# Rows of 512 bytes, two message banks and new orders in a two-layer graph kernel

## The chip, the core and the metric

The kernel runs on one core of a Trainium2 chip. The core has a matrix engine (TensorE, PE in the profile; its weight loads are PEld), a vector engine (VectorE, DVE), an activation engine (ScalarE, ACT), a general engine (GpSimd, POOL) and a queue engine (SyncE, SP). 16 DMA engines move data between HBM and the on-chip memory. The metric is the device time of one execution in microseconds, the median over runs.

## The reference

There are 50,000 nodes of 128 features and 12,500 edges, sorted by destination. Two message layers follow one another, each behind a layer norm and added to its input:

```python
h = jnp.maximum(_layernorm(x, axis=-1), 0.0)
x = x + _L0_gnn_ref(h, Ws, bs, edge_index, edge_type_5)
h = jnp.maximum(_layernorm(x, axis=-1), 0.0)
x = x + _L1_gnn_ref(h, edge_index, edge_type_16, ...)
```

The first layer takes, for each relation, the mean over the edges into a node of a linear map of the source's row; the output is cut to the first 128 columns. The second applies this twice, with layer norm and leaky ReLU behind each:

```python
W = jnp.einsum('rb,bio->rio', comp, weight)      # 16 relations from 8 bases
m = xW[src, et] * norm[seg][:, None]             # norm: 1 / count of (relation, dst)
out = jax.ops.segment_sum(m, dst, num_segments=N) + x @ root + bias
```

## The kernel before

**Tiles.** The edges are cut into NG = 25 groups of GE = 500, each of TG = 4 tiles of P = 125. Work on edge rows lies either as rows (125 partitions, 4 × 128 values) or turned (128 feature partitions, 500 edges). All 50,000 nodes also pass through a dense path: 100 items of 500 nodes, each in three thirds of six or seven steps (X, Y and Z in the order tables), so that three items are under way at a time. The dense items are spread over the stages P, A and B as filling.

**Stages.** After a prologue (0 to 50 us) stage P (50 to 304 us) counts the edges per relation and node and stores, on POOL, which row of the edge table belongs to a node. Stage A (304 to 885) computes the first layer for each group and stores, per group, the rows `ne` and `ne2` in table `tab1`, `ye` in `tab2`, `x1e` in `x1_dram` (these are SP's stores in pass_a), two dense outputs `outr` and the turned rows `fo` in `own_dram`. Stage B (918 to 1287) is the first half of the second layer, with dense items; it reads the sources' rows from `tab1` and stores `ye` in `tab2`. Stage C (1324 to 1717) is the second half, without dense items; it reads from `tab2`, adds the row `x1b`, loaded from `x1_dram`, and scatters the result into the output by destination.

**Orders.** In each stage every engine runs through the same written list of steps per group (ORDER_P, ORDER_A, ORDER_B, ORDER_C) and executes those that are its own, so an engine's order in a stage is the list's. In B and C the steps of the message path of group i+1 (M, N) stand among those of group i's own rows (U). Steps N: PE turns the four gathered tiles (N0), ACT brings them to `fe` or `te` (N1), DVE makes the leaky ReLU in C (N2). Steps M: at the odd numbers 1, 3, 5, 7 DVE multiplies `fe` with two rows of coefficients (`scaled`, L1369), and from 3 to 10 PE multiplies one basis each into the bank E1 (L1046, eight matmuls that accumulate). At M11 DVE sums along the edges with a scan, which carries the last column to the next group (`agg`, `carry`, L1375 and L1378). Steps U: PE multiplies the own rows with the root (U0, L1054, bank E2), DVE adds own, bias and scan (U1, `msg`, L1384), PE turns that back to rows in E2 (U2, L910), ACT takes squares and a root (U3), DVE makes `ye` (U4), PE turns it (U5), ACT applies gain and bias (U6), DVE the leaky ReLU (U7, `fo`), and in C PE turns it back (U8) and DVE adds it to `x1b` (U9, L1398). I0 is POOL's gather for group i+2 (a copy of the indices, then four indirect DMAs, L657). In C POOL runs the gather for i+2 and then the scatter of i (L683, L688). Of the dense steps, DVE's zd (leaky ReLU, L1174) waits for ACT's affine step fd (L743), and that for a turn on PE.

**Rows.** The views of a group's rows for DMA are made by one helper, in which partition p holds the four consecutive edges 4p to 4p+3:

```python
def rows_of(t, r0, i):
    return t[bass.ds(i * GE + r0, GE), :].rearrange("(p t) f -> p t f", p=P)
```

So a partition's 2048 bytes are one piece in HBM. Turned data stand in the order of edges, hence matmuls whose output is in tiles write through a strided view (`in_tiles`) and turns back to rows read their columns with a stride of four (`by_edge`). The steps with DMA on SP wait in the order of pass_a, pass_b and pass_c; loads of x and of coefficients are on ACT's queue.

## Time and profile before

| | |
|---|---|
| median of 3 runs | 1733.41 us (1731.3 to 1743.46) |
| profiled execution | 1739.24 us, span 1737.3 us, mean granted PE clock 0.866 |
| busy: PE, DVE, POOL, ACT | 1283.1, 1221.7, 982.3, 949.1 us |
| DMA queues q1 (SP), q10 (ACT), q0 (POOL) | 22.1%, 20.5%, 8.5% of 16 engines |
| read from and written to HBM | 198.40 MB, 77.85 MB |

Two kinds of views follow. Sums over a stretch (busy time, groups of instructions by line, waits, queues) say how full an engine is and what it waited for; single rows with a start time show the order of things. "Idle before" is the time in which the engine stood still ahead of the instructions of a group, put down to what ended last. A share of DMA is that of all 16 engines.

### The profile page before, as it was taken

Reading aid. Unit: us, or ns where it says so; the run is one execution under the profiler, and the core shown is the slowest. Engines: PE = TensorE matmul, PEld = TensorE weight load, DVE = VectorE, ACT = ScalarE, POOL = GpSimd, SP = SyncE. Lnnn points to the kernel's source line nnn. Section 1 sums busy time; section 2 is a strip of 40 time slices with the busy share of each in tenths; the row PEclk is TensorE's granted clock in tenths of the full one; section 3 lists DMA queues with packets and bytes.
Section 4 is the critical chain, followed back from the end, with each engine's and each line's share of the span. In section 5 each row is a group of like instructions: output and inputs, shape, how many; then the busy total and the mean of one; then the engine's idle time right before and its main releaser. Section 6 shows DMA issues by size and latency. Waiting matters only on the chain. (4 is left out here: it accounts for less than half of the span.)

```text
span 1737.3 us, 25789 instructions
## 1 busy us (share of the span) xinstructions
PE 1283.1 (74%) x5891; PEld 911.6 (52%) x5891; DVE 1221.7 (70%) x3210; ACT 949.1 (55%) x3701; POOL 982.3 (57%) x888
## 2 busy tenths in 40 slices
PE   2877778677777677677758999999967667767674
PEld 1767667466666566566635555555543333333332
DVE  5777776777777687777738888888855465565563
ACT  1666665688888788888835655656531111111111
POOL 6454555677766676666334334443314677676774
PEclk9788886688888788888869999999987898998997
DMA  4344443454444445454356666666754556565451
GB/s 109 72 98 98 93 101 93 107 149 143 147 150 146 142 152 148 143 159 143 121 172 222 238 230 222 228 240 238 233 193 138 173 186 196 170 194 195 159 196 37
DMA packets 134468, 276.89 MB, mean 159 GB/s; under 512 B 46359, under 2 KB 76774, under 8 KB 128024
## 3 DMA queue, kind: packets, MB, share of 16 engines
q1 hardware_dynamic: 68344, 117.21, 22.1%
q10 hardware_dynamic: 19680, 126.98, 20.5%
q0 software_dynamic: 46400, 32.22, 8.5%
q8 instruction: 16, 0.26, 0.1%
q14 instruction: 28, 0.23, 0.0%
HBM read 198.40 MB, written 77.85 MB: 159 GB/s over the span
## 5 line engine op out<-in xcount | busy, mean ns | idle before, releaser
L1046 PE MATMUL bank<-scaled,wt 128*128 128x500 f32 x800 | 406.6, 635 | 74.6 <-DVE scaled L1369 74.4
L904 PE MATMUL bank<-ident,nd 125*128 125x125 f32 x1200 | 235.3, 335 | 207.2 <-DVE nd L1169 182.3
L657 POOL DMA_INDIRECT gat<-tab,nowidx x200 | 290.7, 1454 | 91.3 <-POOL nowidx L545 45.6
L539 POOL DMA_INDIRECT gat<-in_x,nowidx x200 | 253.0, 1265 | 140.2 <-DVE x1e L1330 87.2
L904 PEld LDWEIGHTS bank<-ident,nd 125*128 125x128 f32 x1200 | 170.7, 174 | 274.4 <-DVE nd L1169 123.0
L722 ACT ACTIVATE sq_d<-bank 125x128 bf16<-125x128 f32 x800 | 208.7, 275 | 150.6 <-PE bank L921 132.7
L1046 PEld LDWEIGHTS bank<-scaled,wt 128*128 128x128 f32 x800 | 148.6, 206 | 229.5 <-issue 124.8
L1369 DVE TENSOR_TENSOR scaled<-fe,coefb 128x1000 f32<-128x1000 f32 x200 | 233.4, 1194 | 33.8 <-ACT fe L738 17.2
L1174 DVE SCALAR_TENSOR_TENSOR zd<-fd 128x500 f32<-128x500 f32 x200 | 134.8, 674 | 110.6 <-ACT fd L743 110.6
L731 ACT ACTIVATE nd<-xin,mv_d 125x128 f32<-125x128 f32 x400 | 164.0, 483 | 72.0 <-DVE mv_d L1164 72.0
L743 ACT ACTIVATE fd<-bank,ln 128x500 f32<-128x500 f32 x200 | 152.0, 760 | 77.7 <-PE bank L904 75.6
L722 ACT ACTIVATE sq_e<-bank 125x128 bf16<-125x128 f32 x300 | 77.4, 268 | 188.7 <-PE bank L910 184.4
L688 POOL DMA_INDIRECT out<-x1b,nowout x100 | 127.0, 1270 | 93.8 <-issue 85.9
L583 POOL DMA_INDIRECT node_row<-nowrow x100 | 136.7, 1367 | 51.2 <-issue 33.7
L722 ACT ACTIVATION_READ_ACCUMULATOR sq_d<-bank 125x1 f32 x800 | 165.4, 207 | 0.0
L743 ACT ACTIVATE te<-bank,ln 128x500 f32<-128x500 f32 x75 | 57.2, 762 | 193.0 <-PE bank L904 193.0
L545 POOL COPY nowidx<-sidx 125x4 int32 (+1 forms) x50 | 15.1, 302 | 244.0 <-PE bank L904 166.6
L600 POOL DMA_INDIRECT rowsrc<-node_row,nowsrc x100 | 124.9, 1249 | 33.8 <-issue 24.2
L1169 DVE TENSOR_TENSOR nd<-bank,mv_d 125x512 f32<-125x512 f32 x200 | 138.3, 692 | 6.9
L921 PEld LDWEIGHTS bank<-wt,zd 128*125 128x125 f32 x800 | 137.9, 242 | 5.8
L921 PE MATMUL bank<-wt,zd 128*125 128x128 f32 x800 | 134.3, 324 | 0.0
L915 PE MATMUL bank<-bias,onesb 96*125 96x512 bf16 x225 | 105.9, 471 | 19.5 <-DVE bsum L1226 16.8
(144 smaller groups left out, 2306.5 us busy)
## 6 DMA issues: line engine op xcount, KB each, us to landing
coefb<-coef_dram ACTq DMA_DIRECT2D x50, 2000.0 KB, 8.2
out<-outr SPq DMA_DIRECT2D x100, 250.0 KB
xin<-in_x ACTq DMA_DIRECT2D x96, 250.0 KB
tab<-ne SPq DMA_DIRECT2D x50, 250.0 KB
tab<-ye SPq DMA_DIRECT2D x50, 250.0 KB
own_dram<-fo SPq DMA_DIRECT2D x50, 250.0 KB, 7.4
own<-own_dram SPq DMA_DIRECT2D x50, 250.0 KB, 5.8
dstb<-in_dst_ext SPq DMA_DIRECT2D x25, 250.5 KB, 5.0
```

Source lines behind the costliest of these rows:

```text
L539: pool.indirect_dma_start(out=gat[:, q, j, :], out_offset=None, in_=x, in_offset=bass.IndirectOffsetOnAxis(ap=nowidx[:, q, j:j + 1], axis= ...
L583: pool.indirect_dma_start(out=node_row, out_offset=bass.IndirectOffsetOnAxis(ap=nowrow[:, q, j:j + 1], axis=0), in_=nowrow[:, q, TG + j:TG ...
L657: pool.indirect_dma_start(out=gat[:, q, j, :], out_offset=None, in_=tab, in_offset=bass.IndirectOffsetOnAxis(ap=nowidx[:, q, j:j + 1], axi ...
L722: t = nc.scalar.activation(sq[:, j, :], b[0:P, j * D:(j + 1) * D], ACT.Square, accum_out=mv[:, j, SUM:SUM + 1])
L731: t = nc.scalar.activation(dst[:, j, :], rows[:, j, :], ACT.Identity, bias=mv[:, j, SHIFT:SHIFT + 1], scale=mv[:, j, INV:INV + 1])
L743: nc.scalar.activation(dst, src_, ACT.Identity, bias=ln[:, 2 * l + 1:2 * l + 2], scale=ln[:, 2 * l:2 * l + 1]).then_inc(done, 1)
L904: t = nc.tensor.transpose(b[:, j * P:(j + 1) * P], rows[:, j, :], ident[0:P, 0:P])
L921: t = nc.tensor.matmul(o, cols[:, e], wt[:, l, 0, :], start=False, stop=last and more is None)
L1046: nc.tensor.matmul(in_tiles(E1[:, 0:GE]), wt[:, l, 1 + b, :], tiles(scaled[:, b % NS, :]), start=(b == 0), stop=(b == B1 - 1)).then_inc(m_ ...
L1169: v.tensor_tensor(dst[:, :, :], rows4(b), mv[:, :, INV:INV + 1].to_broadcast([P, TG, D]), ALU.mult).then_inc(done, 1)
L1174: v.scalar_tensor_tensor(dst, t_, SLOPE, t_, ALU.mult, ALU.max).then_inc(done, 1)
L1369: v.tensor_tensor(scaled[:, b % NS:b % NS + PAIR, :], fe[:, q, :].unsqueeze(1).to_broadcast([128, PAIR, GE]), coefb[:, q, b:b + PAIR, :], ...
```

## The change

1. `rows_of` gives partition p the edges p, p+125, p+250, p+375 of the group: each partition's transfer is four pieces of 512 bytes. This holds for the stores of `ne`, `ne2`, `ye` (A and B) and `x1e` and the load of `x1b`. Rows and turned data are then in one order, and the strided views `in_tiles`, `tiles` and `by_edge` fall away, also in the counting matmuls of P (L971).
2. The indices are loaded as 100 rows of 125, turned by three transposes instead of 12, with DVE steps over fewer elements for each partition.
3. The messages accumulate in two banks by turns (E1, E3), own rows in bank 6, turns of gathered rows in bank 7. The scan becomes the step V0 of group i itself, one iteration later than M11 stood. Waits on reuse name what these banks need. Turns N of group i+2 come in iteration i in B too.
4. Gathers run three groups ahead, with three ahead of the loop; in C gather i+3 and scatter i follow the order's I0 and O0, the scatter's indices have two buffers and its semaphore is split in two. The load of own rows waits for the own matmul instead of the turn.
5. ORDER_B and ORDER_C are new.

```diff
 def rows_of(t, r0, i):
-    return t[bass.ds(i * GE + r0, GE), :].rearrange("(p t) f -> p t f", p=P)
+    return t[bass.ds(i * GE + r0, GE), :].rearrange("(t p) f -> p t f", p=P)
...
-coef_bank = bank[6]
+coef_bank = own_bank = bank[6]
+turn_bank = bank[7]
+msg_bank = [E1, E3]
...
-ORDER_B = steps_in("X0 Z0 N0 N1 X1 Z1 U0 U1 M0 Y0 M1 Z2 U2 M2 M3 U3 Y1 M4 U4 M5 M6 I0 M7 Y2 X2 M8 Z3 X3 "
-                   "U5 Y3 Z4 Y4 X4 M9 U6 M10 X5 Z5 U7 Y5 M11 Z6 X6")
-ORDER_C = steps_in("M0 M1 U0 U1 M2 M3 U2 U3 M4 U4 M5 M6 U5 M7 U6 U7 M8 U8 N0 N1 M9 U9 N2 M10 M11")
+ORDER_B = steps_in("Z0 X0 U0 I0 X1 Z2 N0 M1 Y0 Z1 V0 X2 U1 Z3 M3 U2 M4 Y1 Z4 M5 U4 Y2 Z5 Y4 U3 N1 M6 "
+                   "M7 U5 Y3 X4 X3 Z6 Y5 U6 M8 X5 M9 M10 X6 U7")
+ORDER_C = steps_in("I0 U0 M1 V0 U1 M3 U3 M4 U6 U2 M5 N1 N0 M6 U4 U5 M7 M8 U8 U7 M9 O0 N2 M10 U9")
...
-                    reuse(sp, st_out, 16 * TG * i)
+                    reuse(sp, st_out[1 - q], 16 * TG * (k + q))
...
                 for x_ in ORDER_B:
-                    if x_[0] == "I" and ahead2(i, k, q):
-                        gather_m(tab1, *ahead2(i, k, q), 0)
+                    if x_[0] == "I" and ahead3(i, k, q):
+                        gather_m(tab1, *ahead3(i, k, q), 0)
...
-                if type(i) is not int or i < NG - 2:
-                    gather_m(tab2, i + 2, k + 1, q, 1)
-                scatter(i, q)
+                for x_ in ORDER_C:
+                    if x_[0] == "I" and ahead3(i, k, q):
+                        gather_m(tab2, *ahead3(i, k, q), 1)
+                    elif x_[0] == "O":
+                        scatter(i, k, q)
...
-                c = (m * TG + j) * 32
-                t = nc.tensor.transpose(E1[0:P, c:c + NG], turn[:, m, j:GE:TG], ident[0:NG, 0:NG])
+                t = nc.tensor.transpose(E1[0:P, m * 128:m * 128 + NT], turn[:, m, :],
+                                        ident[0:NT, 0:NT])
...
-                                                 prodc[:, t_:GE:TG], take[:, :], start=True, stop=True)
+                                                 prodc[:, t_ * P:(t_ + 1) * P], take[:, :], start=True, stop=True)
...
-                        reuse(pe, m_agg, m)
+                        reuse(pe, m_agg, m if l and type(i) is int and i == 0 else m - 1)
...
-                        nc.tensor.matmul(in_tiles(E1[:, 0:GE]), wt[:, l, 1 + b, :], tiles(scaled[:, b % NS, :]),
+                        nc.tensor.matmul(msg_bank[q][:, 0:GE], wt[:, l, 1 + b, :], scaled[:, b % NS, :],
...
-                    reuse(pe, m_out if l else m_tt, i)
-                    nc.tensor.matmul(in_tiles(E2[:, 0:GE]), wt[:, l, 0, :], tiles(own[:, q, :]), start=True, stop=True
+                    reuse(pe, m_sum, n - 1)
+                    nc.tensor.matmul(own_bank[:, 0:GE], wt[:, l, 0, :], own[:, q, :], start=True, stop=True
...
-                    turn_back(E2, total, by_edge=True).then_inc(m_y, 1)
+                    reuse(pe, m_out if l else m_tt, i)
+                    turn_back(E2, total).then_inc(m_y, 1)
```

Where the instructions stand now is seen at three places. On DVE in an iteration of B, before: the dense zd steps, the leaky step `fo` and, behind them, the scan (`agg`) of the group whose last message matmul PE has just ended.

```order
L1174 SCALAR_TENSOR_TENSOR zd2<-fd2 128x500 [waits d_t2]
L1174 SCALAR_TENSOR_TENSOR zd<-fd1 128x500 [waits d_t]
L1174 SCALAR_TENSOR_TENSOR fo<-te2 128x500 [waits m_tt,st_z]
L1373 REGISTER_ALU
L266 REGISTER_ALU [waits m_mm]
L1375 ISA [waits carried]
L1375 SCALAR_TENSOR_TENSOR agg<-cont,carry,bank3 128x500
L1378 COPY carry<-agg 128x1 [waits m_agg]
L266 ISA [waits d_back]
L1201 TENSOR_TENSOR outr<-xin,bank2 125x512 [waits d_st0]
```

After, in the same stage: the scan of group i (L1372) with one scaled pair of the next group (L1364) ahead of it and one behind it, and the total (`msg`) close behind.

```order
L1364 TENSOR_TENSOR scaled<-fe,coefb 128x1000 [waits m_mm]
L1153 RECIPROCAL mv_d2<-mv_d2 125x4 [waits d_sd2]
L1164 TENSOR_TENSOR nd2<-bank1,mv_d2 125x512 [waits d_rs2]
L271 REGISTER_ALU [waits m_mm]
L1372 ISA [waits carried]
L1372 SCALAR_TENSOR_TENSOR agg<-cont,carry,bank3 128x500
L1375 COPY carry<-agg 128x1 [waits m_agg]
L1152 REGISTER_ALU
L1153 RECIPROCAL mv_d<-mv_d 125x4 [waits d_sd]
L1154 ISA
L1159 SCALAR_TENSOR_TENSOR mv_d<-mv_d 125x4 [waits d_rs]
L1381 SCALAR_TENSOR_TENSOR msg<-bank6,bcol,agg 128x500 [waits m_own]
```

The scan has moved from the end of an iteration to its first third, and it reads bank 3 or 5 by turns.

On PE in B, before: the turn of the gathered tiles (`gat`), the own matmul, a dense turn, the turn of the message back to rows, and the first message matmuls of the next group behind a wait for the scan (m_agg).

```order
L266 REGISTER_ALU [waits g_s1]
L904 MATMUL bank3<-ident,gat 128x125 [waits m_agg]
L904 MATMUL bank3<-ident,gat 128x125 x3
L1052 ISA
L1054 MATMUL bank4<-own,wt 128x4x125 [waits m_tt,ld_e0]
L904 MATMUL bank2<-ident,nd2 128x125 [waits d_out,d_yn2]
L904 MATMUL bank2<-ident,nd2 128x125 x3
L910 MATMUL bank4<-ident,msg 125x128 [waits m_sum]
L910 MATMUL bank4<-ident,msg 125x128 x3
L1045 ISA [waits m_agg,dve_const]
L1046 MATMUL bank3<-scaled,wt 128x4x125 [waits m_sc] x2
```

After: the own matmul in bank 6 with a wait for the previous total (m_sum), the turn of gathered tiles in bank 7, one message matmul, and then the turn of the message.

```order
L1047 MATMUL bank6<-own,wt 128x500 [waits m_sum,ld_e0]
L902 MATMUL bank2<-ident,nd2 128x125 [waits d_out,d_yn2]
L902 MATMUL bank2<-ident,nd2 128x125 x3
L1029 ISA
L271 REGISTER_ALU [waits g_s0]
L902 MATMUL bank7<-ident,gat 128x125 [waits m_g]
L902 MATMUL bank7<-ident,gat 128x125 x3
L1038 ISA [waits m_agg,dve_const]
L1039 MATMUL bank5<-scaled,wt 128x500 [waits m_sc]
L907 MATMUL bank4<-ident,msg 125x128 [waits m_tt,m_sum]
L907 MATMUL bank4<-ident,msg 125x128 x3
```

The message matmuls write 500 columns in one piece where they wrote 4 × 125, and the wait m_agg is now for the scan two groups back.

On POOL in the loop of C, before: the gather into the buffer that was turned last in m_gT0, and the scatter behind one common semaphore.

```order
L545 ISA [waits slots_ready,m_gT0]
L545 COPY nowidx<-sidx 125x4
L270 ISA
L657 DMA gat<-tab2,nowidx 125x128 [waits now_ready,idx_split]
L657 DMA gat<-tab2,nowidx 125x128 x3
L266 REGISTER_ALU
L270 ISA [waits st_out]
L683 ISA [waits slots_ready]
L683 COPY nowout<-tidx 125x4
L688 DMA out<-x1b,nowout 50000x128 [waits m_out,out_now,slots_ready]
L688 DMA out<-x1b,nowout 50000x128 x3
```

After: the gather for the third group ahead, into the other buffer, and the scatter with a semaphore for each buffer.

```order
L540 ISA [waits slots_ready,m_gT1]
L540 COPY nowidx<-sidx 125x4
L275 ISA
L652 DMA gat<-tab2,nowidx 125x128 [waits now_ready,idx_split]
L652 DMA gat<-tab2,nowidx 125x128 x3
L271 REGISTER_ALU
L275 ISA [waits st_out0]
L679 ISA [waits slots_ready]
L679 COPY nowout<-tidx 125x4
L684 DMA out<-x1b,nowout 50000x128 [waits m_out,out_now,slots_ready]
L684 DMA out<-x1b,nowout 50000x128 x3
```

Gather and scatter keep their places; the gather is for a group one later, and the scatter's indices wait for the scatter two groups back.

## Rows read from the trace of the kernel before

**Rows 1.** Stages: length; PE, PEld, DVE, ACT, POOL busy (instructions); PEclk, DMA, GB/s.
```profile
50.00:304.00 254.00, 198.81 (x1041) 178.44 (x1041) 192.18 (x567) 163.74 (x630) 134.31 (x115) 0.79 0.41 95
304.00:885.00 581.00, 412.58 (x2362) 349.03 (x2363) 446.64 (x1598) 477.23 (x1849) 373.49 (x358) 0.81 0.47 141
...
918.00:1287.00 369.00, 343.34 (x1519) 210.17 (x1518) 304.49 (x630) 214.31 (x875) 134.24 (x109) 1.00 0.65 227
...
1324.00:1717.00 393.00, 279.27 (x812) 141.74 (x812) 226.12 (x288) 70.69 (x263) 265.82 (x227) 0.92 0.54 177
```

**Rows 2.** L1384 in B: count, ns min/median/max, first to last start.
```profile
L1384 DVE SCALAR_TENSOR_TENSOR msg<-bank,bcol,agg x25: 727/729/740, 917.7 to 1287.5; 128x500 f32<-128x500 f32 x25
```

**Rows 3.** Groups of DVE, 950 to 1250: busy us, mean ns | idle before.
```profile
L1174 DVE SCALAR_TENSOR_TENSOR zd<-fd 128x500 f32<-128x500 f32 x38 | 25.7, 676 | 33.9 <-ACT fd L743 33.9
L1375 DVE TENSOR_TENSOR_SCAN agg<-cont,carry,bank 128x500 f32<-128x500 f32 x16 | 20.1, 1255 | 8.5 <-PE bank L1046 8.5
```

**Rows 4.** Groups of POOL in C, 1360 to 1680, same columns.
```profile
L657 POOL DMA_INDIRECT gat<-tab,nowidx x78 | 113.5, 1455 | 35.7 <-issue 17.7 <-POOL nowidx L545 17.7 <-DMA out<-x1b,nowout 0.3
L688 POOL DMA_INDIRECT out<-x1b,nowout x76 | 97.6, 1285 | 58.1 <-issue 58.1
```

**Rows 5.** C: first scatter (timeline), last gather (chain), PE's wait (us, times, longest).
```profile
1334.84 1.36 POOL L688 DMA_INDIRECT out<-x1b,nowout  x1 [16.13 <-issue]
...
1692.79 0.45 POOL gat L657
...
PE bank L904 <- DMA gat<-tab,nowidx: 51.7, 20, 4.9
```

**Rows 6.** Timeline of POOL in C, an undelayed scatter: start, us, idle before.
```profile
1499.13 1.22 POOL L688 DMA_INDIRECT out<-x1b,nowout  x1 [1.01 <-issue]
```

**Rows 7.** DMA, 400 to 880: queues (packets, MB, share of 16), issues.
```profile
q1 hardware_dynamic: 25697, 48.34, 31.1%
q0 software_dynamic: 15010, 10.14, 10.9%
q10 hardware_dynamic: 5539, 10.91, 6.1%
...
out<-outr SPq DMA_DIRECT2D x42, 250.0 KB
```

**Rows 8.** P to A: L971, wait of POOL, gather, DVE (by line, waits, timeline).
```profile
L971 PE MATMUL bank<-take,scaled x158: 383/386/420, 99.8 to 292.8; 128*125 128x22 f32 x158
...
POOL nowrow L575 <- DMA node_row<-nowrow: 72.0, 22, 5.2
...
325.34 1.21 POOL L539 DMA_INDIRECT gat<-in_x,nowidx  x1 [0.30 <-issue]
...
338.40 0.86 DVE L1148 BATCH_NORM_STATS2 st_e<-gat 125x6 f32<-125x128 f32 x4
```

**Rows 9.** DMA queue q1, 4 to 6 us, then 14 to 16 us.
```profile
q1 hardware_dynamic: 138, 0.25, 35.0%
...
q1 hardware_dynamic: 494, 0.24, 43.3%
```

**Rows 10.** DMA queue q1, 1292.5 to 1294.5 us.
```profile
q1 hardware_dynamic: 69, 0.14, 26.9%
```

**Rows 11.** Wait of DVE for x in A: us in total, times, longest.
```profile
DVE st_d L1148 <- DMA xin<-in_x: 15.6, 14, 2.4
```

**Rows 12.** Groups of PE, 950 to 1250: turns of msg and zd.
```profile
L910 PE MATMUL bank<-ident,msg 128*125 128x128 f32 x79 | 23.3, 417 | 0.0
L910 PE MATMUL bank<-ident,zd 128*125 128x128 f32 x76 | 11.4, 273 | 0.0
```

**Rows 13.** DMA queues, 930 to 1280 us.
```profile
q10 hardware_dynamic: 6001, 51.83, 42.6%
q1 hardware_dynamic: 12521, 23.40, 17.5%
q0 software_dynamic: 6720, 5.47, 5.6%
```

More of the change, by code:

```diff
@@ L49 @@
 NX = 4
+SRC_, DST_, OUT_ = 0, 1, 2
 def gnn_kernel(nc, x, src, dst_ext, dst_both, et_both, et5, w0, b0, v1, comp1, root1, bias1, g1, be1,
@@ L101, in gnn_kernel @@
         take = sb("take", [128, 2 + BLK + 2 * B1])
-        raw = sb("raw", [NG, 3, GE], I32)
-        turn = sb("turn", [NG, 3, GE])
-        lastf = sb("lastf", [NG, GE])
+        raw = sb("raw", [NT, 3, P], I32)
+        rawf = sb("rawf", [NT, 3, P])
+        turn = sb("turn", [NT, 3, P])
+        lastf = sb("lastf", [NT, P])
         gidx = sb("gidx", [P, NG, 2 * TG], I32)
@@ L331, in ahead2, with ahead3, message_group @@
             return None if type(i) is int and i > NG - 3 else (i + 2, k + 1, q)
-        def message_group(kind, i, k, q, l):
-            return ahead2(i, k, q) if l and kind == "N" else ahead(i, k, q)
-        turn_bank = [E1, D1]
+        def ahead3(i, k, q):
+            return None if type(i) is int and i > NG - 4 else (i + 3, k + 1 + q, 1 - q)
+        def message_group(kind, i, k, q):
+            return ahead2(i, k, q) if kind == "N" else ahead(i, k, q)
         def uses(q):
@@ L698, in pass_c @@
             def pass_c(i, k, q):
-                if type(i) is not int or i < NG - 2:
-                    gather_m(tab2, i + 2, k + 1, q, 1)
-                scatter(i, q)
+                for x_ in ORDER_C:
[3 more added lines that the diff above has]
+                        scatter(i, k, q)
             each_group(pool, pass_c, 3)
-            pool.wait_ge(st_out, 16 * TG * NG)
+            for q in range(2):
+                pool.wait_ge(st_out[q], 16 * TG * uses(q))
         @block.scalar
@@ L833, in messages @@
                     if l == 0:
-                        reuse(act, m_mm, B1 * (i - 1))
-                        bring(fe[:, q, :], E1[:, 0:GE], m_gT[q], n, m_g, ACT.Relu)
+                        reuse(act, m_sc, NPR * (i - 1))
+                        bring(fe[:, q, :], turn_bank[:, 0:GE], m_gT[q], n, m_g, ACT.Relu)
                     else:
                         act.wait_ge(m_g, i + NG)
-                        affine(te[:, :], turn_bank[l][:, 0:GE], 0, m_gT[q], n, m_t)
+                        affine(te[:, :], turn_bank[:, 0:GE], 0, m_gT[q], n, m_t)
             def edge_rows(x_, i, l):
@@ L895, in _ @@
             for m in range(3):
-                for j in range(TG):
-                    c = (m * TG + j) * 32
-                    t = nc.tensor.transpose(E1[0:P, c:c + NG], turn[:, m, j:GE:TG], ident[0:NG, 0:NG])
+                t = nc.tensor.transpose(E1[0:P, m * 128:m * 128 + NT], turn[:, m, :],
+                                        ident[0:NT, 0:NT])
             t.then_inc(idx_turned, 1)
@@ L993, in edges @@
                     reuse(pe, t_mean, i)
-                    nc.tensor.matmul(in_tiles(E2[:, 0:GE]), w0t[:, :], tiles(fe[:, 0, :]), start=True, stop=True
-                                     ).then_inc(s_m0, 1)
+                    nc.tensor.matmul(E2[:, 0:GE], w0t[:, :], fe[:, 0, :], start=True, stop=True).then_inc(s_m0, 1)
                     rows_out(E1, fe[:, 0, :], 0).then_inc(s_y, 1)
@@ L1371, in messages, with add_up @@
                                         coefb[:, q, b:b + PAIR, :], ALU.mult).then_inc(m_sc, 1)
[L1372 to L1378 removed]
+            def add_up(i, q, l):
+                m = i + l * NG
+                dve.wait_ge(m_mm, (m + 1) * B1)
+                reuse(dve, carried, m + NG)
+                v.tensor_tensor_scan(agg[:, q, :], grp(cont, i, GE), msg_bank[q][:, 0:GE], carry[:, l:l + 1],
+                                     ALU.mult, ALU.add).then_inc(m_agg, 1)
+                dve.wait_ge(m_agg, m + 1)
+                v.tensor_copy(carry[:, l:l + 1], agg[:, q, GE - 1:GE]).then_inc(carried, 1)
             def edge_rows(x_, i, k, q, l):
```

108 lines of the change are left out of this document (46 added, 62 removed).

## The prediction

> **What bounds the kernel now.** I read the table by stages first, since an average over five stages says little. The counting stage P runs 254 us, stage A 581, stage B 369, stage C 393 [rows 1]. In each I looked for the work that the others wait for.
>
> In B both DVE (304.49 of 369 us) and PE (343.34) are nearly full, at a granted clock of 1.00 [rows 1]. One group takes (1287.5 − 917.7)/24 = 15.41 us, from the first and the last start of the 25 totals [rows 2]. DVE's groups between 950 and 1250 us (19.5 periods) show what is left: before the dense leaky step zd DVE stands 33.9 us for ScalarE, before the scan 8.5 us for the message matmuls [rows 3]. That is 42.4/19.5 = 2.2 us a period, so DVE has 13.2 us of work in 15.4: the order costs 2.2 us, not an engine.
>
> In C the scarce engine is GpSimd: it gathers four tiles at a mean of 1455 ns and scatters four at 1285 [rows 4]. From the first scatter's start (1334.84) to the end of the last gather (1692.79 + 0.45 = 1693.24) lie 22 scatters and 22 gathers, 358.4 us, 16.3 us a pair [rows 5]. The idle time before the scatters is 58.1 us in 76 instructions, 3.06 us per group of four; an undelayed group needs 1.01 ahead of the first [rows 6] and three gaps of 0.30 (as the gathers' 17.7 us in 58 gaps, [rows 4]), 1.91 in all. So 1.15 us a group is waiting for the rows, and the pair without it is 15.15 us. PE in turn stands 51.7 us in 20 waits for a gather to land [rows 5]: the two wait for each other by turns.
>
> In A ScalarE and DVE are the busiest (477 and 447 of 581 us, [rows 1]), in a chain that the change leaves alone. But A moves much data: per group two loads of x, two dense outputs and four of the stores that change. 42 dense outputs between 400 and 880 us are 21 groups [rows 7], 22.86 us each.
>
> In P DVE waits for ScalarE, but GpSimd's own chain of row stores runs beside it without a break: 72.0 us in 22 waits for its previous store to land [rows 8].
>
> **The rows of 512 bytes.** A 250-KB transfer of 125 partitions is now 500 rows of 512 B instead of 125 rows of 2048 B. Both sizes are priced by early loads. From 4 to 6 us almost only 2048-B rows run: 138 packets took 35.0% of 16 engines for 2 us, 11.2/138 = 81 ns each. From 14 to 16 us small rows run: 494 packets of 0.24 MB (486 B) took 43.3%, 28 ns each [rows 9]. 35.0% of 16 is 5.6 engines: such a transfer, however long its queue, uses about five engines, 25 packets on each. It costs 25 × 81 = 2.03 us on these five, and after the change 100 × 28 = 2.80: +0.77 us. The Trainium skill ("DMA: Bandwidth & Descriptors", section "Why a DMA increments its semaphore by 16 and not by 1") says that a transfer uses the largest count up to 16 that divides the outer sizes, which is 5 for 125 rows; the trace's 35.0% agrees.
>
> What do these five have free in A? The queues together took 31.1 + 10.9 + 6.1 = 48.1% of 16 engines over 480 us [rows 7], 3694 engine-us. Of it the eight transfers of 125 rows are 21 × 8 × 125 × 0.081 = 1701; the rest, spread over 16, is 125 us each. The five carry 1701/5 + 125 = 465 of 480 us: 22.1 us a group, 0.7 free. Four stores add 4 × 0.77 = 3.1, so the five would need 25.2 us: +2.4 us a group, +57 us over 24. The other end is nothing, for two reasons. A packet's time is stretched where two transfers share an engine, so 22.1 overstates the load. And stores may have their own price: 69 packets of 2 KB, the landing of a lone store of ye, took 26.9% of 16 engines for 2 us, 125 ns each [rows 10], which leaves room for four packets of 28. What waits for DMA in A today is little, 15.6 us in 14 waits on loads of x [rows 11], which are issued by another queue than the stores. I take 0.8 us a group, a third of the upper end: **A +19 us**.
>
> **B.** The scan of group i moves from the end of iteration i−1, where it stood right behind the last message matmuls, into iteration i, behind the first scaled pair of the next group. Two banks let PE go on meanwhile. The zd steps move apart, each behind a scaled pair, so that ScalarE's affine step has 1.2 us or more to end. Nothing is added on DVE. On PE the turn of the message loses its stride: four at 417 ns become four at 273 [rows 12], −0.58 us. The operations of both engines, laid end to end in the new order with these durations and each wait honoured, give 13.2 us on DVE and no wait over 0.3. What then ends last may be DMA: per period three 125-row transfers beside the coefficients. By the shares (42.6 + 17.5 + 5.6 = 65.7% of 16 over 350 us, [rows 13]) the five engines carry 3679 engine-us less 68 × 125 × 0.081 = 689, over 16, plus 689/5, together 325 of 350 us: 14.3 of 15.41 us, with the longer store 15.1. So the new period lies between 13.2 and 15.1 us. I take 13.9, nearer to DVE's work, since the share is stretched where the 2000-KB coefficients overlap with everything else: (15.41 − 13.9) × 24 = **−36 us** (between −53 and −7). The third gather ahead in B changes nothing: GpSimd is busy 134 of 369 us [rows 1].
>
> **C.** The order on GpSimd becomes three gathers, then gather i+3 and scatter i. One scatter less lies ahead of the last gather, and every gather is a whole round earlier than PE needs it, so the mutual wait goes: the rows for scatter i depend on a gather that ended a scatter and a gather ago. From 1334.84: 21 pairs × 15.15 = 318 us instead of 358.4, −40; the copies and the first iteration may keep part of the 1.15, so I take half of it: 21 × 15.7 = 330, −28. DVE (226 of 393 us) and PE (279) have room [rows 1]. The end behind the last gather stays 44 us. **C −28 us** (between −16, if only the re-pairing counts, and −61, with gathers and scatters of 1.21 us).
>
> **P and the setup.** The counting matmuls read contiguous weights. A strided one takes 386 ns [rows 8]; if it falls to the 273 of the contiguous turn of zd [rows 12], eight per group save 0.9 us, 22 over P. But the start of A needs GpSimd's row chain, then its look-ups and gathers: the last source gather is issued from 325.34 to 326.55 and has to land, and DVE reads its rows at 338.40 [rows 8]. DVE can gain at most 11.8 us less the landing; I take 5. The index setup, three transposes instead of 12 and DVE steps over 375 elements instead of 1500, starts GpSimd's chain some 3 us earlier. **−8 us**, between −3 and −12.
>
> **Sum.** −8 + 19 − 36 − 28 = −53 us on the profiled execution of 1739.24: 1686. That execution is 0.34% above the median of 1733.41, so 1680 on the scale of the runs.
>
> **Rivals.**
> *The smaller rows cost nothing* (0.22). For it: the lone store's 125 ns per packet, and only 15.6 us of waits in A. Against it: five engines that are 465 of 480 us busy by the count. Then A +0, B on DVE's 13.2 (−53), C −28, P −8: −89, 1650, or 1645 on the median's scale. The Trainium skill ("DMA: Bandwidth & Descriptors", section "Specifications") puts the least transfer for full rate at 512 B, which speaks for this case; no row here shows a store of that size.
>
> *Five engines become the bound of A: slower than before* (0.11). All the stores of A go through the same five. They carry 22.1 − 4 × 2.03 = 14.0 us a group without the four stores, and these bring 400 packets. At 28 ns A becomes 25.2 us, still a gain in all. The rest brings 72 us, 3.0 a group, so the change is even at (25.9 − 14.0)/400 = 30 ns by this (stretched) count, and loses 1% at 32. At 35 ns A takes 28.0 us, +123, B at 15.1 or more gives −7, C −28 and P −8: +80, 1819, or 1813. For it: the thin margin between 28 and 30. Against it: the count overstates the load, and few in A wait for a store.
>
> *The new orders move the waits instead of removing them* (0.15). B's chain from turn to ScalarE to zd stays as long, and with the scan behind another step a wait may show at the total or at the own matmul, which now wants the previous total. With 15.0 left in B (−10), C by the re-pairing alone (−16), P −3, A +19: −10, 1729 or 1723. Against it: in the laid-out order each of these has over 0.3 us to spare.
>
> **Chances and range.** My forecast has 0.52, reaching from 1655 to 1705. The range reaches to the first rival below and to the third above, 1635 to 1728. A difference of 1% (17 us) is about what the measurement can tell from no change. Faster: 0.51 + 0.22 + 0.05 = 0.78. Same: 0.01 + 0.10 + 0.01 = 0.12. Slower: 0.10.
>
> **What would show it.** Right: 25 totals in B about 13.9 us apart, no wait of zd for ScalarE above a few us in sum; in C scatter groups 15.2 to 15.7 us apart and PE's waits for gathers gone; the message turn at 273 ns; A between 22.9 and 24 us a group with the waits for x at some 20 to 40 us. Wrong: A above 25 us a group with waits for stores (the second rival), B at 13.2 and A unchanged (the first), or new waits of DVE in B at the total or the scan (the third).

## The result and the profile after

The changed kernel takes 1682.83 us in the median of 4 runs (1680.31 to 1687.98), the kernel before on the same chip 1735.41. The ratio is 0.9695, 95% interval 0.9651 to 0.9739. The profiled execution is of 1681.9 us span, 55.4 less than before, at a mean granted PE clock of 0.851.

The stage view of the changed kernel, cut at the same events as [rows 1] (P, A, B, C; the columns are the same):

```profile
50.00:292.00 242.00, 173.54 (x1042) 148.36 (x1041) 192.22 (x565) 162.80 (x632) 131.98 (x115) 0.85 0.45 99
292.00:880.00 588.00, 409.45 (x2379) 342.21 (x2379) 449.23 (x1605) 477.64 (x1849) 374.62 (x355) 0.80 0.48 139
920.00:1263.00 343.00, 316.56 (x1514) 197.69 (x1513) 299.76 (x627) 219.22 (x871) 148.54 (x108) 0.99 0.71 245
1303.00:1663.00 360.00, 280.62 (x812) 141.67 (x812) 228.45 (x290) 68.32 (x263) 261.88 (x227) 0.85 0.61 194
```

P, B and C have become shorter by 12, 26 and 33 us while DVE's busy time in each has hardly moved (192, 300 and 228 us for 192, 304 and 226), and A longer by 7. Three lines divide the span more sharply: the first and the last start (us, at the end of each line) of DVE's first look at a group in A, of the total in B and of the addition to `x1b` in C. First those of the changed kernel:

```profile
L1143 DVE BATCH_NORM_STATS2 st_e<-gat x100: 269/276/286, 284.3 to 831.9; 125x6 f32<-125x128 f32 x100
...
L1381 DVE SCALAR_TENSOR_TENSOR msg<-bank,bcol,agg x25: 728/732/737, 920.1 to 1263.5; 128x500 f32<-128x500 f32 x25
...
L1395 DVE TENSOR_TENSOR x1b<-x1b,bank x25: 686/687/690, 1312.3 to 1670.2; 125x512 f32<-125x512 f32 x25
```

and those of before for A and C (the total stands in [rows 2]):

```profile
L1148 DVE BATCH_NORM_STATS2 st_e<-gat x100: 272/276/288, 296.3 to 841.9; 125x6 f32<-125x128 f32 x100
...
L1398 DVE TENSOR_TENSOR x1b<-x1b,bank x25: 686/689/690, 1333.1 to 1724.7; 125x512 f32<-125x512 f32 x25
```

| us | before | after | difference | forecast |
|---|---|---|---|---|
| start to first look in A (setup, P) | 296.3 | 284.3 | −12.0 | −8 |
| first look in A to first total in B | 621.4 | 635.8 | +14.4 | +19 |
| first to last total in B | 369.8 | 343.4 | −26.4 | −36 |
| last total to first addition in C | 45.6 | 48.8 | +3.2 | 0 |
| first to last addition in C | 391.6 | 357.9 | −33.7 | −28 |
| rest | 12.6 | 11.7 | −0.9 | 0 |
| span | 1737.3 | 1681.9 | −55.4 | −53 |

**B.** DVE's groups after, in the columns of [rows 3]: its wait for ScalarE ahead of zd (33.9 us there) and for the matmuls ahead of the scan (8.5) are gone. In their place stands a wait of `ye` for its own previous store, and, in the list of waits, one for loads of x. Together they are 33 us, 1.4 a period.

```profile
L1169 DVE SCALAR_TENSOR_TENSOR zd<-fd 128x500 f32<-128x500 f32 x40 | 26.8, 670 | 0.0
L1372 DVE TENSOR_TENSOR_SCAN agg<-cont,carry,bank 128x500 f32<-128x500 f32 x15 | 18.7, 1246 | 0.0
L1164 DVE TENSOR_TENSOR ye<-bank,mv_y 125x512 f32<-125x512 f32 x20 | 13.8, 691 | 24.4 <-DMA tab<-ye 23.5
...
DVE ye L1164 <- DMA tab<-ye: 23.5, 12, 3.4
DVE st_d L1143 <- DMA xin<-in_x: 9.7, 9, 1.8
```

**A.** DVE's waits in A by name (us, times, longest), from 304 to 885 us in both kernels. Before it waited 80.6 us for ScalarE (last line) and 15.6 for x [rows 11]. After, the wait for x is nearly gone, new waits for two stores have come, and the wait for ScalarE has shrunk by as much: 96 us before, 97 after.

```profile
DVE mv_d L1153 <- ACT mv_d L715: 49.5, 31, 3.3
DVE outr L1196 <- DMA out<-outr: 34.4, 17, 3.6
DVE x1e L1325 <- DMA x_dram<-x1e: 11.3, 11, 2.9
DVE st_d L1143 <- DMA xin<-in_x: 1.8, 2, 1.4
...
DVE mv_d L1158 <- ACT mv_d L715: 80.6, 27, 3.3
```

At the end of A the queue of SyncE shows what became of the stores. The issue of a store of rows, 0.25 to 0.4 us before, takes up to 7.65 us. SyncE's issues from 304 to 885 us take 119 us in sum before and 513 after, and 126 in e1_long_rows below, so they grow with the short rows; by what way no run shows. POOL's first gather for B waits for a store into `tab1`, and PE for the gather.

```profile
849.27 7.65 SPq L431 DMA_DIRECT2D tab<-ne  x1
856.96 2.37 SPq L378 DMA_DIRECT2D out<-outr  x1
859.38 1.01 SPq L449 DMA_DIRECT2D tab<-ne  x1
860.49 4.45 SPq L452 DMA_DIRECT2D own_dram<-fo  x1
...
885.41 0.18 POOL L540 COPY nowidx<-sidx 125x4 int32<-125x4 int32 x1 [40.52 <-DMA tab<-ne]
...
902.55 1.06 PE L902 MATMUL bank<-ident,gat 125*128 125x125 f32 x4 [22.62 <-DMA gat<-tab,nowidx]
```

**C.** POOL's groups, in the columns of [rows 4]: the idle time ahead of 82 scatters is 40.7 us, 1.99 for a group of four, which is the undelayed 1.91 of [rows 6] and 0.08. The gathers still stand on PE's list of waits, with more than the 51.7 us of [rows 5]: PE now waits for POOL, no longer POOL for PE. The split semaphore of the scatter's indices had little to remove: before, POOL stood 0.1 us ahead of 19 copies of them (last line, from before).

```profile
L684 POOL DMA_INDIRECT out<-x1b,nowout x82 | 109.2, 1332 | 40.7 <-issue 40.7
...
PE bank L902 <- DMA gat<-tab,nowidx: 65.7, 20, 5.2
...
L683 POOL COPY nowout<-tidx 125x4 int32 x19 | 7.0, 369 | 0.1
```

**The turns.** The counting matmul (386 ns in [rows 8]) and the turn of the message (417 in [rows 12]) have lost their stride and take 265 and 294 ns (the forecast put 273 for both); the message matmuls themselves, which now write in one piece, are as long as before (583 ns with the strided output, first line; 582 now):

```profile
L1046 PE MATMUL bank<-scaled,wt x260: 582/583/687, 999.7 to 1249.3; 128*128 128x500 f32 x130
...
L1039 PE MATMUL bank<-scaled,wt x249: 582/582/658, 999.8 to 1229.0; 128*128 128x500 f32 x125
...
L968 PE MATMUL bank<-take,scaled x145: 265/265/402, 106.8 to 279.9; 128*125 128x22 f32 x145
...
L907 PE MATMUL bank<-ident,msg 128*125 128x128 f32 x76 | 13.0, 294 | 3.9 <-DVE msg L1381 3.9
```

### The profile page after: what moved, and what is told of

Read it like the earlier page. It is cut to its first block and busy times, and to the rows that moved or that the text cites. A ratio compares the mean times of both kernels' runs of the same rounds, so it can differ in the third digit from the quotient of the medians.

```text
span 1681.9 us, 25776 instructions
## 1 busy us (share of the span) xinstructions
PE 1222.9 (73%) x5882; PEld 855.3 (51%) x5882; DVE 1217.9 (72%) x3211; ACT 951.7 (57%) x3701; POOL 997.2 (59%) x888
## 5 line engine op out<-in xcount | busy, mean ns | idle before, releaser
L902 PE MATMUL bank<-ident,nd 125*128 125x125 f32 x1200 | 228.5, 326 | 183.6 <-DVE nd L1164 163.9
L652 POOL DMA_INDIRECT gat<-tab,nowidx x200 | 303.7, 1519 | 91.5 <-POOL nowidx L540 45.7
L1364 DVE TENSOR_TENSOR scaled<-fe,coefb 128x1000 f32<-128x1000 f32 x200 | 236.9, 1195 | 142.2 <-PE bank L1039 112.7
L902 PEld LDWEIGHTS bank<-ident,nd 125*128 125x128 f32 x1200 | 165.2, 167 | 241.7 <-DVE nd L1164 121.2
L1169 DVE SCALAR_TENSOR_TENSOR zd<-fd 128x500 f32<-128x500 f32 x200 | 134.6, 674 | 55.4 <-ACT fd L743 55.4
L684 POOL DMA_INDIRECT out<-x1b,nowout x100 | 130.8, 1308 | 64.6 <-issue 59.5
L578 POOL DMA_INDIRECT node_row<-nowrow x100 | 134.1, 1341 | 50.8 <-issue 33.9
```

The source lines that it names most:

```text
L578: pool.indirect_dma_start(out=node_row, out_offset=bass.IndirectOffsetOnAxis(ap=nowrow[:, q, j:j + 1], axis=0), in_=nowrow[:, q, TG + j:TG ...
L652: pool.indirect_dma_start(out=gat[:, q, j, :], out_offset=None, in_=tab, in_offset=bass.IndirectOffsetOnAxis(ap=nowidx[:, q, j:j + 1], axi ...
L902: t = nc.tensor.transpose(b[:, j * P:(j + 1) * P], rows[:, j, :], ident[0:P, 0:P])
L1169: v.scalar_tensor_tensor(dst, t_, SLOPE, t_, ALU.mult, ALU.max).then_inc(done, 1)
L1364: v.tensor_tensor(scaled[:, b % NS:b % NS + PAIR, :], fe[:, q, :].unsqueeze(1).to_broadcast([128, PAIR, GE]), coefb[:, q, b:b + PAIR, :], ...
```

## Experiments

All ratios are against the kernel before, run on the same chip. This table has the pieces of the span as above, from the first and last starts of the same three instructions in each profile.

| kernel | ratio (95%) | to A | A to B | B | C |
|---|---|---|---|---|---|
| before | 1 | 296.3 | 621.4 | 369.8 | 391.6 |
| changed | 0.9695 (0.9651–0.9739) | 284.3 | 635.8 | 343.4 | 357.9 |
| e1_long_rows | 0.9572 (0.9514–0.9631) | 294.0 | 624.1 | 329.3 | 358.7 |
| e2_rows_only | 1.0045 (1.0018–1.0071) | 294.4 | 613.7 | 370.1 | 397.2 |
| e3_c_two_ahead | 1.075 (1.0716–1.0784) | 291.4 | 617.3 | 341.6 | 545.6 |
| e4_one_bank | 0.9674 (0.9591–0.9757) | 296.2 | 610.8 | 339.6 | 359.9 |
| e5_ye_two | 0.9651 (0.9590–0.9712) | 291.5 | 623.7 | 344.5 | 356.6 |
| e6_half_scatter | 0.9347 (0.9268–0.9426) | 289.3 | 620.2 | 339.4 | 310.2 |
| e9_c_old_order | 0.9652 (0.9558–0.9747) | 288.3 | 628.3 | 343.9 | 360.6 |
| e10_b_old_order | 0.9894 (0.9819–0.9970) | 293.2 | 631.7 | 383.0 | 357.6 |
| e11_x_first | 0.9518 (0.9471–0.9565) | 289.2 | 624.2 | 329.1 | 358.4 |
| e12_tiny_out | 0.9351 (0.9334–0.9368) | 285.4 | 606.6 | 320.1 | 357.8 |
| e13_x_first_ye_two | 0.9568 (0.9523–0.9613) | 295.0 | 623.1 | 336.4 | 354.5 |
| e14_split_stores | 0.9365 (0.9338–0.9392) | 295.5 | 612.3 | 314.5 | 358.0 |

One profile is not the mean. The first two columns of pieces vary by some 12 and 25 us between profiles of kernels whose code there is the same (changed, e3, e4, e5, e6 and e9).

### What the short rows cost: long rows with everything else changed

The table's and `x1_dram`'s rows lie as before, and so do the row numbers; each edge still finds its row, and the matmuls stay contiguous.

```diff
-            return t[bass.ds(i * GE + r0, GE), :].rearrange("(t p) f -> p t f", p=P)
+            return t[bass.ds(i * GE + r0, GE), :].rearrange("(p t) f -> p t f", p=P)
...
-            nc.gpsimd.iota(slotno[:, :], [[P, NT]], base=E, channel_multiplier=1, **exact)
-            nc.gpsimd.iota(tidx[:, :, TG:2 * TG], [[TG * P, NG], [P, TG]], base=0, channel_multiplier=1)
+            nc.gpsimd.iota(slotno[:, :], [[GE, NG], [1, TG]], base=E, channel_multiplier=TG, **exact)
+            nc.gpsimd.iota(tidx[:, :, TG:2 * TG], [[GE, NG], [1, TG]], base=0, channel_multiplier=TG)
```

> The changed kernel with one thing undone: a partition's rows lie together again in HBM (2048 bytes in one piece for ne, ne2, ye, x1e and x1b), and the row numbers that say where an edge's row lies follow. Matmuls, banks, orders and gathers stay as changed. Theory (the 512-byte rows overfill the five DMA engines that these stores use: a backlog at the end of A, waits for the stores of ye and loads of x in B): the gap from A's last moments to B's first total falls from 88.8 to about 77 us, A's period from 22.8 to about 22.5, B's from 14.3 to 13.3, waits of DVE for the ye store vanish; about 1640 us in all (1630 to 1655). Rival (the rows cost nothing, gap and uneven B come from the new orders): within 5 us of the changed kernel's 1683.

Measured: 1669.31 us, ratio 0.9572: faster than the changed kernel, but above the range of the theory. DVE's waits in B:

```profile
DVE st_d L1143 <- DMA xin<-in_x: 14.7, 12, 2.6
DVE ye L1164 <- DMA tab<-ye: 5.5, 10, 0.9
```

The wait for the store of `ye` fell from 23.5 to 5.5 us and B by 14 us; so in B the short rows have a price, as the theory says, if less than the 24 us it gave. In A the theory fails. The step from the first look to the first total is 624.1 us here, 624.2 and 623.1 in the two later kernels with long rows, and on average 622.7 (610.8 to 635.8) in the six with short ones and the same start of B. The 14 us that the changed kernel's profile shows in A are the upper end of a scatter, not a price.

### The rows without the orders

The kernel before with `rows_of` in its new form, contiguous operands (`in_tiles`, `tiles`, `by_edge` taken out) and the new index setup.

```diff
-    return t[bass.ds(i * GE + r0, GE), :].rearrange("(p t) f -> p t f", p=P)
+    return t[bass.ds(i * GE + r0, GE), :].rearrange("(t p) f -> p t f", p=P)
...
-                        nc.tensor.matmul(in_tiles(E1[:, 0:GE]), wt[:, l, 1 + b, :], tiles(scaled[:, b % NS, :]),
+                        nc.tensor.matmul(E1[:, 0:GE], wt[:, l, 1 + b, :], scaled[:, b % NS, :],
...
-                    turn_back(E2, total, by_edge=True).then_inc(m_y, 1)
+                    turn_back(E2, total).then_inc(m_y, 1)
```

> The kernel before with the short rows alone: 512-byte rows, contiguous operands of the matmuls, and the new index setup; old banks, old orders, gathers two ahead. Theory: P and setup gain 12 us, A with its end loses 14, B gains at most 0.3 us a period since its waits (zd for ScalarE, scan for PE) stay, C gains nothing since POOL bounds it: 1725 to 1740 us. Rival (contiguous matmuls and turns are where the gain of the whole change comes from): 1700 us or less.

Measured: 1744.89 us, ratio 1.0045, just above the range of the theory. The rows and the contiguous operands alone bring nothing: B's period is 15.42 us as before, since its waits don't lie with the message turn, and C stays with POOL. A is 8 us shorter here, in which single profiles can't be told from chance.

### Gathers in C

Two groups ahead instead of three, in the new order:

```diff
-            gather_m(tab2, 2, 1, 0, 1)
...
-                    if x_[0] == "I" and ahead3(i, k, q):
-                        gather_m(tab2, *ahead3(i, k, q), 1)
+                    if x_[0] == "I" and ahead2(i, k, q):
+                        gather_m(tab2, *ahead2(i, k, q), 1)
```

> The changed kernel with gathers in C two groups ahead instead of three (two ahead of the loop, then gather i+2 and scatter i). Theory (C is bound by POOL, and the mutual wait of gather and rows returns): the scatters stand 15.9 to 16.4 us apart instead of 15.1, and one scatter more lies ahead of the last gather: 1700 to 1720 us. Rival (C's gain comes from the order of the compute steps and the later scan): 1683 to 1690 us.

Measured: 1869.09 us, ratio 1.075. Both numbers were far off: C's period is 22.7 us. POOL in C, one gather's end and the next scatter, and PE's wait:

```profile
1407.24 0.19 POOL L679 COPY nowout<-tidx 125x4 int32 x1
1418.44 1.23 POOL L684 DMA_INDIRECT out<-x1b,nowout  x1 [11.00 <-issue]
...
PE bank L901 <- DMA gat<-tab,nowidx: 218.4, 20, 11.3
```

POOL stands 11.0 us after each gather: the new order turns the gathered rows (N0) in the middle of the iteration, PE takes its steps in order, and so everything behind N0, the addition of this group too, waits for the gather that POOL has just issued. The third gather ahead is thus no small help but what the new order stands on. And the other way round, the old order (turn late, scan first) with three gathers ahead:

```diff
-ORDER_C = steps_in("I0 U0 M1 V0 U1 M3 U3 M4 U6 U2 M5 N1 N0 M6 U4 U5 M7 M8 U8 U7 M9 O0 N2 M10 U9")
+ORDER_C = steps_in("I0 V0 M0 M1 U0 U1 M2 M3 U2 U3 M4 U4 M5 M6 U5 M7 U6 U7 M8 U8 N0 N1 M9 U9 O0 N2 M10")
```

> The changed kernel with C's old order (turn of the gathered rows late in the iteration, scan at its start), gathers three ahead as changed. Theory (three gathers ahead take the mutual wait away, POOL then sets the pace whatever the order): scatters 15.0 to 15.5 us apart, 1680 to 1692 us. Rival (the new order is needed too): scatters 16 us or more apart, 1705 us or more.

Measured: 1677.99 us, ratio 0.9652; C's period is 15.02 us, with the new order 14.91. The gathers three ahead make C's gain, and the order adds nothing to it (with short rows, the banks and the split semaphore in place; the rows alone leave C at 16.55, e2). That POOL then sets the pace, half of the scatters shows:

```diff
-                for j in range(TG):
+                for j in range(TG // 2):
                     pool.indirect_dma_start(
                         out=out, out_offset=bass.IndirectOffsetOnAxis(ap=nowout[:, q, j:j + 1], axis=0),
```

> The changed kernel with two of the four scatter instructions of each group left out, so half of the rows of the output are not written; all else as changed. Theory (POOL is the bound of C): each pair is shorter by two scatters and two gaps, 2 x (1.3 + 0.3) = 3.2 us, so scatters stand 11.7 to 12.2 us apart: 1600 to 1615 us. Rival (the chain from landing through PE, ACT and DVE to the rows bounds C): under 1 us a group, 1660 us or more.

Measured: 1620.36 us, ratio 0.9347. C's period falls from 14.91 to 12.93 us, by 2.0 of the 3.2 us taken out. So POOL is the bound in the changed kernel, with some 2 us of room before something else becomes one, presumably the chain through PE, ACT and DVE (the edit also takes out half of the scatters' DMA, which no run separates); that chain was not far, contrary to what I had written.

### Banks and order in B

One message bank:

```diff
-        msg_bank = [E1, E3]
+        msg_bank = [E1, E1]
...
-                        reuse(pe, m_agg, m if l and type(i) is int and i == 0 else m - 1)
+                        reuse(pe, m_agg, m)
```

> The changed kernel with one message bank instead of two: the first message matmul of the next group waits for this group's scan, as before. Theory (the place of the steps in the list makes B's gain, and V0 stands ahead of M3 in the list anyway): B's period rises by 0 to 0.5 us, C stays with POOL; 1680 to 1695 us. Rival (the second bank is what takes PE's and DVE's waits away): B back to 15 us or more, 1700 us or more.

Measured: 1678.07 us, ratio 0.9674, B's period 14.15 us. The second message bank brings nothing that can be measured in this order; the banks for own rows and turns are in place here, and no run takes them out. The old order:

```diff
-ORDER_B = steps_in("Z0 X0 U0 I0 X1 Z2 N0 M1 Y0 Z1 V0 X2 U1 Z3 M3 U2 M4 Y1 Z4 M5 U4 Y2 Z5 Y4 U3 N1 M6 "
-                   "M7 U5 Y3 X4 X3 Z6 Y5 U6 M8 X5 M9 M10 X6 U7")
+ORDER_B = steps_in("V0 X0 Z0 N0 N1 X1 Z1 U0 U1 M0 Y0 M1 Z2 U2 M2 M3 U3 Y1 M4 U4 M5 M6 I0 M7 Y2 X2 M8 Z3 X3 "
+                   "U5 Y3 Z4 Y4 X4 M9 U6 M10 X5 Z5 U7 Y5 Z6 X6")
```

> The changed kernel with B's old order, the scan of group i at the start of iteration i (next to where M11 stood), everything else as changed: two banks, gathers three ahead, short rows. Theory (the order is what removed the 2.2 us of waits a period): zd waits for ScalarE again, some 30 us in 20 periods, and B's period is 15.0 to 15.5 us; 1700 to 1712 us. Rival (banks, or the earlier turn of the gathered rows, are what counts): B's period 14.5 or less, 1690 us or less.

Measured: 1721.13 us, ratio 0.9894, more than the theory gave; B's period is 15.96 us. DVE's waits in B:

```profile
DVE zd L1169 <- ACT fd L743: 37.5, 21, 1.8
DVE outr L1196 <- PE bank L907: 17.2, 21, 0.9
```

The wait of zd for ScalarE is back, 37.5 us, with a second one of 17.2 for a turn on PE; the scan's wait for the matmuls (8.5 us in [rows 3]) is not. The order is worth 383.0 − 343.4 = 40 us of B in these two profiles, more than the whole gain of B; with the scan at the start of the old order that order is a little worse than it was (15.96 us for 15.41).

### What DVE still waits for in B and A: latency, queue or engines

Two buffers for `ye` in B (the store of group i−2 must have landed instead of i−1), with short rows:

```diff
-        ye = sb("ye", [P, TG, D])
+        ye = sb("ye", [P, 2, TG, D])
...
-                        reuse(dve, st_zn, 16 * i)
+                        reuse(dve, st_zn[q], 16 * k)
```

> The changed kernel with two buffers for ye in B, so that DVE need not wait for the previous store of ye (23.5 us of waits in B now). Theory (in B the five engines themselves are the bound): the wait moves to loads of x, of own rows or of coefficients; B gains 0 to 8 us, 1675 to 1683. Rival (only the one buffer and the store's latency make the wait): the 23.5 us go, B's period falls to about 13.4, 1660 us.

Measured: 1677.72 us, ratio 0.9651, B 344.5 us: no gain in B. The wait has moved to the total, which waits for own rows, and to `fo`, which waits for its store:

```profile
DVE msg L1382 <- PE bank L1048: 15.8, 5, 5.6
DVE fo L1170 <- DMA own_dram<-fo: 10.6, 10, 2.1
```

With long rows, the load of x issued ahead of the coefficients, and then two buffers for `ye` as well:

```diff
-                    next_coefs(i, q, l)
+                    if l:
+                        next_coefs(i, q, l)
                     for x_ in order:
                         if x_[0] in "XYZ":
                             dense(x_, steps_b(i, k, q, four))
+                            if x_[:2] == ("Z", 0):
+                                next_coefs(i, q, l)
```

> The kernel with long rows (e1_long_rows) and one step moved in B: ScalarE issues the 2000-KB load of coefficients behind the load of x instead of ahead of it, on the same queue. Theory (DVE's remaining 14.7 us of waits for x in B stand there because x queues behind the coefficients on ACT's ring): these waits fall below 5 us, B's period from 13.7 to 13.3 us; 8 to 12 us less than the 1669 of e1_long_rows, 1655 to 1662. Rival (the DMA engines are simply full in B): the wait goes to the coefficients or to ye, 1665 to 1672 us.

> The kernel e11_x_first with two buffers for ye in B. Theory: with long rows only 5.5 us of waits for the ye store are left, so 2 to 5 us less than e11_x_first. Rival (with the engines full a second buffer only moves the wait, as with short rows): no difference beyond 3 us.

Measured: 1658.84 us (0.9518) and 1666.65 us (0.9568). The first median lies where its theory put it, but the profile does not bear it out: B is 329.1 us, as without the edit (329.3), and the wait for x has become one for the coefficients. So the rival holds, and the 10 us between the medians are within the intervals. The second buffer brings nothing either; the wait for the coefficients is 19.5 us there.

```profile
DVE scaled L1367 <- DMA coefb<-coef_dram: 10.7, 8, 2.1
```

After each of the three edits DVE waits for another transfer. That is what one would expect of full engines; the next two kernels ask which engines. First less load: the dense output's stores move 5 of 125 partitions.

```diff
-                sp.dma_start(dense_rows(out, n), outr[:, par, :, :]).then_inc(d_st[par], 16)
+                sp.dma_start(dense_rows(out, n)[0:5], outr[0:5, par, :, :]).then_inc(d_st[par], 16)
```

> The changed kernel with short rows, but each store of a dense output moves only 5 of its 125 partitions: most of the dense output is not written; all waits and steps stay. It frees about 2 us of the five engines per item, two items a group in A and one in B. Theory (these five engines are what DVE waits for): A's period is a steady 22.2 us, the gap from A's last moments to B's first total falls to about 76 us, in B the waits for the ye store and for x vanish and the period is 13.2 to 13.5: 1640 us or less. Rival (the waits are the latency of single stores): B at 14 us or more, 1665 us or more.

Measured: 1629.79 us, ratio 0.9351; A's period is 21.98 us, the gap behind it 79 us, B's period 13.34, near what was expected. DVE's wait for the store of `ye` in B falls to 2.0 us, though that store is as it was, so it is not the latency of this store alone; the wait for x stays at 7.9.

```profile
DVE ye L1164 <- DMA tab<-ye: 2.0, 3, 0.9
```

Then the same bytes over more engines, with long rows: each store of 125 partitions in two, of 112 and of 13, with the counts of its semaphore doubled (six stores; one is shown).

```diff
-                sp.dma_start(rows_of(tab2, 0, i), ye[:, :, :]).then_inc(st_zn, 16)
+                for lo, hi in ((0, 112), (112, P)):
+                    sp.dma_start(rows_of(tab2, 0, i)[lo:hi], ye[lo:hi, :, :]).then_inc(st_zn, 16)
...
-                        reuse(dve, st_zn, 16 * i)
+                        reuse(dve, st_zn, 32 * i)
```

> The kernel e11_x_first (long rows, load of x ahead of the coefficients) with each store of 125 partitions in two: 112 partitions and 13. Theory (a transfer of 125 partitions loads only five engines, 25 rows of 2048 bytes each; one of 112 can use 16 engines, 7 rows each): the five engines carry 8 rows a store instead of 25, so in A 6 stores free about 8 us a group. A's period goes to a steady 22.0 us with DVE's waits for x gone, the gap behind A stays near 77 us, B's period goes to 13.3 us: 1630 to 1642 us, about that of e12_tiny_out. Rival (which engines carry a store makes no difference; its bytes and rows do): 1655 us or more, and SyncE's doubled issues may make it longer.

Measured: 1633.09 us in the median of 6 runs, ratio 0.9365 (0.9338 to 0.9392): 3.4% under the changed kernel's 0.9695, with the whole output written. The totals of B are 907.8 to 1222.3 us, a period of 13.10; the largest waits of DVE in B are these, and A's first line is again the wait for ScalarE alone, with no wait for x or a store of rows:

```profile
L1390 DVE SCALAR_TENSOR_TENSOR msg<-bank,bcol,agg x25: 728/731/739, 907.8 to 1222.3; 128x500 f32<-128x500 f32 x25
...
DVE scaled L1373 <- DMA coefb<-coef_dram: 3.7, 5, 1.2
DVE fo L1178 <- ACT te L749: 1.5, 1, 1.5
...
DVE mv_d L1162 <- ACT mv_d L721: 77.6, 24, 3.3
DVE zd L1178 <- ACT fd L749: 13.3, 22, 0.8
```

Bytes, rows and their length are those of e11_x_first; what differs is the share of each engine and twice as many issues for these stores, and 26 us are gone (1.5% of the kernel before, the intervals apart). A lone store of `ye` shows the spread. With long rows, 1253 to 1254 us in e1_long_rows, it takes 31.1% of 16 engines, 5.0, and moves 0.12 MB in that microsecond; split, 1227 to 1228 us in e14_split_stores, it takes 83.3%, 13.3 engines, and moves 0.25 MB:

```profile
q1 hardware_dynamic: 61, 0.12, 31.1%
...
q1 hardware_dynamic: 149, 0.25, 83.3%
```

So in B the five engines were the bound beside DVE: its period falls from 13.72 to 13.10, about the 13.2 of DVE's work. In A the wait for x is gone, but its 612.3 us are within the 610.8 to 635.8 of profiles with undivided stores, so a gain there is not shown.

## Why the prediction came out right, and which terms did not

The forecast was 1680 us, the result is 1682.83, and the spans differ by −55.4 us where −53 were summed. Point by point:

**B, the order: right.** The profile of before put 2.2 us a period down to the order, and 13.2 us to DVE's work. The waits named there (zd, scan) are gone, the old order brings the larger one, of zd, back (e10), and with the engines of DMA relieved the period is 13.10 (e14). **B, the period: too small a price for DMA.** I took 13.9 between 13.2 and 15.1; it is 14.31 in the changed kernel, 14.14 to 14.35 in the six profiles with the same order and short rows. The mechanism was the one I gave, the five engines (e12, e14), and its size 1.1 us a period instead of 0.7. The short rows are 0.6 of it (13.72 with long rows).

**C: right in mechanism, a sixth of the size missed.** I gave POOL's pair 15.15 us without its waits and took 15.7; C's period is 14.91, the waits for the rows gone altogether (1.99 of idle time where 1.91 are unavoidable). The step "I take half of it" was timid. One reading was off: the last gather of before does not end at 1693.24, which is a point of the chain inside the third of its four instructions; the fourth ends at 1696.46 (line below), so the 22 pairs took 361.6 us, 16.4 a pair. After, the 21 pairs take 322.5 us, and the end behind the last gather is 45.3 us for 40.8. The sign "PE's waits for gathers gone" did not come: they are 65.7 us. The reading that PE and DVE "have room" was too easy: half of the scatters gives 12.93, so the room is 2 us, and with two gathers ahead the new order costs 7.8 us a group (e3).

```profile
1695.06 1.40 POOL L657 DMA_INDIRECT gat<-tab,nowidx  x1 [0.30 <-issue]
```

**A: the step that failed.** I took a third of the upper end, +19. The profile of the changed kernel shows +14.4, but that execution is the longest of six with the same A, and their mean, 622.7, is that of long rows (and within 2 us of before). The prices were near: a lone store of short rows, 1271.3 to 1273.3 us, has 336 packets in 33.1% of 16 engines for 2 us, 31.5 ns each (I had 28), still 5.3 engines (first line). The 125 ns of [rows 10], on which the other end leaned, are not the rule for 2048 bytes: a dense store alone, 1290.5 to 1292 us of before, has 96 packets in 33.3% for 1.5 us, 83 ns each (second line), and the store of `ye` in e1_long_rows (above) 82. The third line is the load in A, 400 to 860 us after: 33.5% over 460 us and 20 groups, where [rows 7] has 31.1% over 480 us and 21. That is 9.5 engine-us more a group, an estimate of 1.9 us on each of five, where I counted 3.1.

```profile
q1 hardware_dynamic: 336, 0.18, 33.1%
...
q1 hardware_dynamic: 96, 0.19, 33.3%
...
q1 hardware_dynamic: 54076, 45.78, 33.5%
```

What failed is the step from load to time. The queue's share rose, SyncE's issues grew, and DVE waited for stores; but these waits fell into time in which it would have waited for ScalarE (96 us of waits before, 97 after), and those for the loads of x, on the other queue, fell to 1.8 us, not the 20 to 40 that I gave as a sign. The backlog shows only where something needs the last store, at the end of A: the gap to B's first total is 77 to 89 us with short rows and 76 to 79 with long ones.

**P: nearly the size, for a wrong reason.** I capped DVE's gain by POOL's chain of row stores. It was no cap: DVE's first look stands at 296.3 us, ahead of the chain's last store, the 338.40 of [rows 8] is its third, and that row has no idle time before it. The chain also got shorter by itself: it starts 3.7 us earlier, as forecast, its waits for its own landings fell from 72.0 to 59.4 us, and its last store is issued at 287.43 us instead of 306.24. DVE's loop gained half a microsecond a group. Its wait for ScalarE ahead of zd fell from 50.7 to 35.6 us in P, and to 35 to 39 in the other profiles with the counting matmuls at 265 ns (I had put 273). In most of these a wait of 4 to 10 us for a load of `et5b` takes part of it back: the first look in A lies from 284.3 to 296.2 us between profiles with the same code, so −12 is a lucky execution. The mean of the twelve other kernels with the short counting path is 292, −4 against the one profile of before.

**The rivals.** That the rows cost nothing holds in A, as far as single profiles tell, and not in B. That the five engines make A slower does not hold: its count, 25.2 us needed of 22.9, overstated the load as I had feared. That the orders only move waits was half true: the waits went from ScalarE and PE to DMA, at half the size.

The sum came out right because the errors went both ways: +10 in B and +3 between the stages against −6 in C, −4 in P, −5 in A and −1 in the rest. That is luck, and P and A, which vary by 12 and 25 us from profile to profile, could have moved it by as much.

## What to carry to other kernels

Before changing orders, count for each DMA engine, not for all 16: here the mean share was 0.65 in B while the count had five engines at 14.3 to 15.1 of 15.41 us, and stores split into 112 and 13 partitions gave 26 us, where the second message bank and C's order gave nothing and the short rows cost 14 us in B. A wait that moves to another transfer after each edit (a second buffer, another place in the queue) was here a sign of full engines and not of latency. Look ahead and order belong together: with the turn early in PE's list, C's period was 14.91 us with three gathers ahead and 22.7 with two.
